# Inverse norms of a local attention layer: a power on GpSimd replaced by Ln and Exp on ScalarE

## The chip, the cores and the metric

The kernel runs on one core of a Trainium2 chip. The metric is the device time of one execution in microseconds. A core has five engines that take their instructions in order, each from its own queue, and meet only at semaphores: TensorE (PE), VectorE (DVE), ScalarE (ACT), GpSimd (POOL) and SyncE (SP, which here only starts DMAs).

## The reference

The program is one transformer-like block over a tensor of 4 batches x 1024 tokens x 128 channels: a modulated layer norm, a global attention with 16 heads, a second modulated layer norm, and then two layers, each of a local attention with 8 heads and a gated MLP. Only the local attention matters here:

```python
def l2norm(t):
    return t / jnp.clip(jnp.linalg.norm(t, axis=-1, keepdims=True), 1e-12)
...
q, k, v = jnp.split(shift_token(x) @ wqkv, 3, axis=-1)   # to 8 heads of 64
q = l2norm(q) * qs
k = l2norm(k) * ksc
q, k = rotary_xpos(q, k)
o = local_attention(q, k, v)       # softmax over a window of 64 and the one before
x = x + o @ wo
```

For every token and head the kernel therefore needs the inverse norm of q and of k, 16 numbers per token: one over the square root of the sum of 64 squares, with the sum held at 1e-24 or more.

## The kernel before

The global attention and the layer norms take the first 1,600 us or so and are not touched. `add_local_attention` runs twice, once for each layer, and works through 32 tiles of 128 tokens. Tokens lie in the partitions, channels along the free axis. Inside, each engine has a prologue that brings three tiles in flight and then a loop (`Fori`, 8 rounds of X = 4 tiles) in which tile t is finished while tiles t+1 to t+4 are prepared. The order on each engine is written out by hand; nothing reorders it. For one turn t of the loop:

- DVE: `rotate(t+3)` (adds the cosine and sine parts of the rotated q and k, in `t1`), `reciprocal(0, t)` (of the sums of the softmax, even heads), `normalise_k(t+3)` (multiplies k by its inverse norms; waits for `r_ready`), `maxima(0, t+1)` (row maxima from PSUM, then times q's inverse norm into `nm`), `reciprocal(1, t)`, `add_to_z(t-1)`, `split_tile(t+5)` (a CAST and a subtraction, the high and low part of the next input), `maxima(1, t+1)`, `squares(t+4)` (the sum of squares `ss`, then the clip), `turn_cos(t+4)`.
- POOL: `norms(t+3)` (the power), `normalise(0, t)` and `normalise(1, t)` (the probabilities in `pb` times the reciprocals, one instruction each), `turn_sin(t+4)` (two instructions, L1369 and L1370).
- ACT: `exps(0, t)` (four Exp with the maxima as bias and q's inverse norm `r` as scale), `take_oT(t+1)`, `exps(1, t)`, `copy_qk(t+4)`, `square(t+4)`, `take_v`, `take_pT(0, t)`, `take_pT(1, t)`, `take_qT(t+3)`, `take_kT(t+3)`.
- PE: `project_qk`, `project_v`, `scores(0, t+1)`, `turn_probs(0, t)` (waits for `normalise(0, t)`), `product` (the output projection of tile t-1), `scores(1, t+1)`, `turn_probs(1, t)`, the two transposes `turn(0)` and `turn(1)` of tile t+3, `outputs(t)`.

The inverse norms `r` have two users: DVE in `normalise_k` and `maxima`, and ACT as the scale of the Exps. They are made on POOL, from the clipped sums `ss` and a constant tile `nhalf` of -0.5:

```python
def norms(x, count):                       # in the block of gpsimd, L1354
    pool.wait_ge(ss_ready, count)
    pool.tensor_tensor(r[:, x % X, :], ss[:, :], nhalf[:, :], ALU.pow).then_inc(r_ready, 1)
```

ScalarE has no Ln in this kernel. Its prologue ends with an Exp of one column (`warm`, L1243), ahead of which the load of Exp's table stands.

Of the kernel before, what the change touches and what calls it, by code (L numbers as in the profile page):

```python
# [8 lines left out]
ALU = mybir.AluOpType  # L9
ACT = mybir.ActivationFunctionType  # L10
# [3 lines left out]
P = 128  # L14
# [6 lines left out]
LH, LD = 8, 64  # L21
# [19 lines left out]
@contextmanager  # L41
def semaphores(nc, suffix=""):

    held = []

    def sem(name):
        held.append(nc.alloc_semaphore(name=name + suffix))
        return held[-1]
    yield sem
    nc.clear_and_free_semaphores(held)  # L50
    nc.all_engine_barrier()
# [918 lines left out]
def add_local_attention(nc, m, layer):  # L970
# [6 lines left out]
    NT, X = B * TILES, 4  # L977
# [3 lines left out]
    with ExitStack() as ctx:  # L981
        sb = lambda n, s, d=F32: ctx.enter_context(nc.sbuf_tensor(f"{n}_l{layer}", s, d))
        ps = lambda n, s=(P, CH): ctx.enter_context(nc.psum_tensor(f"{n}_l{layer}", list(s), F32))
        sem = ctx.enter_context(semaphores(nc, f"_l{layer}"))
# [5 lines left out]
        t2 = sb("t2", [P, 2, CH])  # L990
        sq = sb("sq", [P, 2, CH])
        ss = sb("ss", [P, 2 * LH])
        nhalf = sb("nhalf", [P, 2 * LH])
        r = sb("r", [P, X, 2 * LH])
        qT = sb("qT", [P, NP, P])
        kT = sb("kT", [P, NP, HALO + X * P])
# [6 lines left out]
        rs = sb("rs", [P, 2, NP])  # L1003
        pT = sb("pT", [P, 2, CH])
        oT = sb("oT", [P, NP, P])
        warm = sb("warm", [P, 1])
        qk_ps = ps("qk_ps", (P, 2, CH))
        s_ps = ps("s_ps", (P, 2, CH))
        v_ps, ta_ps, tb_ps, o_ps = ps("v_ps"), ps("ta_ps"), ps("tb_ps"), ps("o_ps")

        ready = sem("lready")
        zt_hi, zt_ready = sem("zt_hi"), sem("zt_ready")
        qk_ready, qk_copied, sq_ready, summed, ss_ready, r_ready = (
            sem("qk_ready"), sem("qk_copied"), sem("sq_ready"), sem("summed"), sem("ss_ready"), sem("r_ready"))
        cos_done, sin_done, turned, rot_ready = sem("cos_done"), sem("sin_done"), sem("turned"), sem("rot_ready")
        v_ready, v_copied = sem("v_ready"), sem("v_copied")
        v_shifted = [sem(f"v{x}_shifted") for x in range(X)]
# [33 lines left out]
        @block.sync  # L1051
        def _(sp):
            def shift_v(x):

                sp.dma_start(vs[64:P, x % X, :], v[0:64, x % X, :]).then_inc(v_shifted[x % X], 16)
                sp.dma_start(vs[0:64, (x + 1) % X, :], v[64:P, x % X, :]).then_inc(v_shifted[x % X], 16)

            sp.wait_ge(ready, 2)
            for x in range(3):
                sp.wait_ge(v_copied, x + 1)  # L1060
                shift_v(x)
            with sp.Fori(0, NIT) as it:
                for x in range(X):
                    sp.wait_ge(oT_ready, it * X + x + 2)
                    shift_v(x + 3)
            for x in range(X):
                sp.wait_ge(v_shifted[x], 32 * (NIT + (1 if x < 3 else 0)))
# [118 lines left out]
        @block.scalar  # L1186
        def _(act):
            def exps(e, t, ring):
                act.wait_ge(nm_ready[e], t + 1)
                for q in range(NP):  # L1190
                    h = 2 * q + e
                    ins = act.activation(pb[:, e, q, :], s_ps[:, e, P * q:P * q + P], ACT.Exp,  # L1192
                                         bias=nm[:, e, q:q + 1], scale=r[:, ring, h:h + 1],
                                         accum_out=sums[:, e, q:q + 1])
                ins.then_inc(exp_done[e], 1)

            def copy_qk(count, ring):
                act.wait_ge(qk_ready, count)
                act.activation(qk[:, ring, :, :], qk_ps[:, :, :], ACT.Copy).then_inc(qk_copied, 1)

            def square(count, ring):
                act.wait_ge(qk_copied, count)
                act.activation(sq[:, :, :], qk[:, ring, :, :], ACT.Square).then_inc(sq_ready, 1)

            def take_v(count, x):
                act.wait_ge(v_ready, count)
                act.activation(v[:, x % X, :], v_ps[:, :], ACT.Copy).then_inc(v_copied, 1)

            def take_qT(count):
                act.wait_ge(tq_ready, count)  # L1210
                act.activation(qT[:, :, :].rearrange("p q t -> p (q t)"), ta_ps[:, :], ACT.Copy).then_inc(qT_ready, 1)

            def take_kT(count, x):
                act.wait_ge(tk_ready, count)
                at = HALO + P * (x % X)
                act.activation(kT[:, :, at:at + P], tb_ps[:, :].rearrange("p (q t) -> p q t", q=NP), ACT.Copy)\
                   .then_inc(kT_ready, 1)

            def take_pT(e, t):
                act.wait_ge(pt_ready[e], t + 1)  # L1220
                act.activation(pT[:, e, :], (ta_ps, tb_ps)[e][:, :], ACT.Copy).then_inc(pt_copied[e], 1)

            def take_oT(count):
                act.wait_ge(o_ready, count)
                act.activation(oT[:, :, :].rearrange("p q t -> p (q t)"), o_ps[:, :], ACT.Copy).then_inc(oT_ready, 1)

            act.wait_ge(ready, 2)
            copy_qk(1, 0)
            square(1, 0)
            take_v(1, 0)  # L1230
            copy_qk(2, 1)
            take_v(2, 1)
            act.wait_ge(summed, 1)
            square(2, 1)
            take_qT(1)
            take_kT(1, 0)
            copy_qk(3, 0)
            take_v(3, 2)
            take_qT(2)
            take_kT(2, 1)  # L1240
            act.wait_ge(summed, 2)
            square(3, 0)
            act.activation(warm[:, :], nhalf[:, 0:1], ACT.Exp)  # L1243
            with act.Fori(0, NIT) as it:
                for x in range(X):
                    t = it * X + x
                    exps(0, t, x)
                    take_oT(t + 1)
                    exps(1, t, x)
                    copy_qk(t + 4, (x + 1) % 2)  # L1250
                    act.wait_ge(summed, t + 3)
                    square(t + 4, (x + 1) % 2)
                    take_v(t + 4, x + 3)
                    take_pT(0, t)
                    take_pT(1, t)
                    take_qT(t + 3)
                    take_kT(t + 3, x + 2)
            take_oT(NT + 1)

        @block.vector  # L1260
        def _(dve):
            def split_tile(off, ring, count):
                z = m.Z[:, bass.ds(off, P)] if not isinstance(off, int) else m.Z[:, off:off + P]
                dve.tensor_copy(zt[:, ring, 0, :], z).then_inc(zt_hi, 1)
                dve.wait_ge(zt_hi, count)
                dve.tensor_tensor(zt[:, ring, 1, :], z, zt[:, ring, 0, :].bitcast(F32), ALU.subtract).then_inc(zt_ready, 1)
# [45 lines left out]

            split_tile(0, 0, 1)
            split_tile(P, 1, 2)
            dve.memset(nhalf[:, :], -0.5)
            dve.memset(o_ps[:, :], 0.0)
            dve.memset(vs[0:64, 0, :], 0.0)
            dve.memset(kT[:, :, 0:HALO], 0.0).then_inc(ready, 1)
# [16 lines left out]
            with dve.Fori(0, NIT) as it:  # L1335
                for x in range(X):
                    t = it * X + x
# [13 lines left out]

        @block.gpsimd
        def _(pool):
            def norms(x, count):  # L1354

                pool.wait_ge(ss_ready, count)
                pool.tensor_tensor(r[:, x % X, :], ss[:, :], nhalf[:, :], ALU.pow).then_inc(r_ready, 1)  # L1357

            def normalise(e, t):
                pool.wait_ge(rs_ready[e], t + 1)  # L1360
                p = pb[:, e, :, :]
                pool.tensor_tensor(p, p, rs[:, e, :].unsqueeze(2).broadcast_to([P, NP, P]), ALU.mult).then_inc(pn_ready[e], 1)  # L1362

            def turn_sin(T, ring):

                q = qk[:, ring, :, :].rearrange("p n (h d) -> p n h d", d=LD)
                o = t2[:, :, :].rearrange("p n (h d) -> p n h d", d=LD)
                lo, hi = slice(0, LD // 2), slice(LD // 2, LD)
                pool.tensor_tensor(o[:, :, :, lo], q[:, :, :, hi], table(1, T, lo), ALU.mult)  # L1369
                pool.tensor_tensor(o[:, :, :, hi], q[:, :, :, lo], table(1, T, hi), ALU.mult).then_inc(sin_done, 1)  # L1370


            pool.sem_inc(o_ready, 1)
            pool.sem_inc(ready, 1)
            pool.wait_ge(ready, 2)
            pool.wait_ge(qk_copied, 1)
            turn_sin(0, 0)
            norms(0, 1)
            pool.wait_ge(turned, 1)
            pool.wait_ge(qk_copied, 2)  # L1380
            turn_sin(1, 1)
            norms(1, 2)
            pool.wait_ge(turned, 2)
            pool.wait_ge(qk_copied, 3)
            turn_sin(2, 0)
            with pool.Fori(0, NIT) as it:
                for x in range(X):
                    t = it * X + x
                    norms(x + 2, t + 3)
                    normalise(0, t)  # L1390
                    normalise(1, t)
                    pool.wait_ge(qk_copied, t + 4)
                    pool.wait_ge(turned, t + 3)
                    turn_sin(tile_in_batch(it, x + 3), (x + 1) % 2)
# [245 lines left out]
```

## Time and profile before

| | |
|---|---|
| median of 3 runs | 2700.01 us (2695.78 to 2701.06) |
| profiled execution | 2698.83 us, its span 2697.1 us |
| busy share of the span | PE 88%, DVE 77%, ACT 60%, POOL 54% |
| mean granted TensorE clock | 0.923 of full speed |
| power on GpSimd (L1357) | 68 instructions, 264.5 us busy |

The span is the time from the first to the last instruction. Busy is the time in which an engine carries out an instruction of its own; waiting, branching and starting DMAs do not count. "Idle before" is the time in which an engine stood still just ahead of an instruction, with the instruction of another engine that ended it. The local attention of the first layer runs from about 1,620 to 2,046 us of the span, that of the second from about 2,150 to 2,578 us.

### The profile page before, as it was taken

The numbers are of one execution on the slowest core, as the hardware profiler recorded it, in microseconds if no ns is written. First come the engines' busy times: TensorE is split into PE (matmuls) and PEld (weight loads), VectorE is DVE, ScalarE is ACT, GpSimd is POOL, SyncE is SP. The second block draws the span as 40 slices with busy tenths as digits, with TensorE's granted clock in tenths as the row PEclk, the third lists the DMA queues.
The fourth block names the chain that finished last, engine by engine and source line by source line (L and its number), as shares of the span: only waits on it lengthen the run. The fifth ranks groups of instructions, "written<-read, shape, count | busy, mean of one in ns | idle before, by whom it ended". The sixth has DMA issues, their size and how long they took to land. (4 is left out here: it accounts for less than half of the span.)

```text
span 2697.1 us, 50329 instructions
## 1 busy us (share of the span) xinstructions
PE 2375.4 (88%) x14875; PEld 1791.6 (66%) x14875; DVE 2076.0 (77%) x3297; ACT 1614.2 (60%) x3762; POOL 1449.4 (54%) x971
## 2 busy tenths in 40 slices
PE   5599999999999999999999947788887978888877
PEld 2377777777777777777777715666663556666634
DVE  4488888888888888888888856777776577777755
ACT  2266666666666666666666615767674267767732
POOL 3255555555555555555555536666663066666620
PEclk9599999999999999999999968988887978888879
DMA  4000000000000010000100020101000010100000
GB/s 151 26 18 22 29 22 29 22 29 22 29 22 29 22 33 23 28 29 22 30 21 30 22 86 20 24 19 23 20 19 12 0 24 20 23 19 22 21 8 31
DMA packets 53093, 74.18 MB, mean 28 GB/s; under 512 B 24426, under 2 KB 31516, under 8 KB 52484
## 3 DMA queue, kind: packets, MB, share of 16 engines
q1 hardware_dynamic: 53060, 73.78, 9.4%
q8 instruction: 16, 0.26, 0.0%
q14 instruction: 17, 0.14, 0.0%
HBM read 48.32 MB, written 6.55 MB: 20 GB/s over the span
## 5 line engine op out<-in xcount | busy, mean ns | idle before, releaser
L707 ACT ACTIVATE p<-st 128x512 f32<-128x512 f32 (+3 forms) x769 | 376.8, 490 | 469.2 <-PE st L585 382.7
L773 DVE TENSOR_REDUCE mxp<-sm 128x1 f32<-128x512 f32 (+3 forms) x780 | 405.0, 550 | 120.6 <-PE sm L566 98.2
L849 POOL TENSOR_TENSOR pl<-p,ph 128x512 fp32r<-128x512 f32 (+1 forms) x256 | 293.9, 1148 | 347.4 <-ACT ph L709 325.4
L789 DVE TENSOR_TENSOR pl<-p,ph 128x512 fp32r<-128x512 f32 (+3 forms) x512 | 418.4, 833 | 18.2 <-ACT ph L709 16.0
L709 ACT ACTIVATE ph<-st 128x512 fp32r<-128x512 f32 (+3 forms) x769 | 374.1, 486 | 0.0
L1357 POOL TENSOR_TENSOR r_l<-ss_l,nhalf_l 128x16 f32<-128x16 f32 x68 | 264.5, 3889 | 163.7 <-DVE ss_l L1280 163.4
L597 PE MATMUL po<-ph,vh 128*128 128x512 f32 (+3 forms) x769 | 312.3, 406 | 0.0
L864 POOL TENSOR_TENSOR ql<-qf,qh 96x512 fp32r<-96x512 f32 x132 | 183.1, 1387 | 206.3 <-ACT qh L698 206.3
L600 PE MATMUL po<-pl,vh 128*128 128x512 f32 (+3 forms) x769 | 273.5, 356 | 9.4 <-DVE pl L789 9.4
L563 PE MATMUL sm<-kh,qh 96*128 96x512 f32 (+3 forms) x780 | 272.0, 399 | 1.1 <-DVE mxp L773 1.1
L581 PE MATMUL st<-qh,kh 97*128 97x512 f32 (+3 forms) x769 | 267.8, 348 | 2.7 <-DMA qh<-mrow 2.7
L582 PE MATMUL st<-ql,kh 96*128 96x512 f32 (+3 forms) x769 | 268.6, 349 | 0.0
L583 PE MATMUL st<-qh,kl 96*128 96x512 f32 (+3 forms) x769 | 267.1, 347 | 0.0
L598 PE MATMUL po<-ph,vl 128*128 128x512 f32 (+3 forms) x769 | 264.9, 345 | 0.0
L858 POOL TENSOR_TENSOR qf<-qf,qt 32x512 f32<-32x512 f32 x132 | 180.4, 1367 | 98.6 <-DVE qf L756 84.2
L1192 ACT ACTIVATE pb_l<-s_ps_l,nm_l,r_l 128x128 f32<-128x128 f32 x512 | 228.9, 476 | 0.0
L1362 POOL TENSOR_TENSOR pb_l<-pb_l,rs_l 128x512 f32<-128x512 f32 x128 | 132.7, 1037 | 97.4 <-DVE rs_l L1304 97.4
L1291 DVE TENSOR_TENSOR t_l<-t_l,r_l 128x512 f32<-128x512 f32 x68 | 99.3, 1461 | 107.5 <-POOL r_l L1357 107.5
L600 PEld LDWEIGHTS po<-pl,vh 128*128 128x128 f32 x769 | 145.2, 189 | 47.8 <-DVE pl L789 29.4
L598 PEld LDWEIGHTS po<-ph,vl 128*128 128x128 f32 x769 | 146.3, 190 | 32.7 <-issue 15.3
L597 PEld LDWEIGHTS po<-ph,vh 128*128 128x128 f32 x769 | 147.9, 192 | 29.4 <-issue 15.3
L871 POOL TENSOR_TENSOR ot<-ou,rb 64x1024 f32<-64x1024 f32 x65 | 155.3, 2389 | 22.2 <-DMA rb<-denominators 11.3
(187 smaller groups left out, 5985.1 us busy)
## 6 DMA issues: line engine op xcount, KB each, us to landing
vs_l<-v_l SPq DMA_DIRECT2D x140, 128.0 KB, 2.3
wts<-split_weights SPq DMA_DIRECT2D x34, 512.0 KB, 3.7
rb<-denominators SPq DMA_DIRECT2D x64, 256.0 KB, 3.4
split_weights<-whl SPq DMA_DIRECT2D x2, 2048.0 KB, 7.0
wo<-in_wo_dram SPq DMA_DIRECT2D x34, 64.0 KB, 1.7
X<-in_xT_dram SPq DMA_DIRECT2D x1, 2048.0 KB
tab_of<-in_rot_dram SPq DMA_DIRECT2D x2, 1024.0 KB
out_dram<-X SPq DMA_DIRECT2D x4, 512.0 KB
```

What stands on the lines that cost most here:

```text
L563: mm = pe.matmul(out[:, 0:w], qh[slot][0:96, P * t:P * t + P], kh[slot][0:96, k0:k0 + w], start=True, stop=not diag)
L581: pe.matmul(out[:, 0:w], kh[slot][0:97, k], qh[slot][0:97, x], start=True, stop=False)
L582: pe.matmul(out[:, 0:w], kh[slot][0:96, k], ql[slot][0:96, x], start=False, stop=False)
L583: mm = pe.matmul(out[:, 0:w], kl[slot][0:96, k], qh[slot][0:96, x], start=False, stop=j < 4 * c)
L597: pe.matmul(out, hi, ph[:, s % 3, 0:w], start=(j == 0), stop=False)
L598: pe.matmul(out, lo, ph[:, s % 3, 0:w], start=False, stop=False)
L600: pe.matmul(out, hi, pl[:, s % 3, 0:w], start=False, stop=(j == 4 * c + 3)).then_inc(pv_done, 1)
L707: act.activation(p32[:, s % 3, 0:w], st[s % 2][:, 0:w], ACT.Exp)
L709: act.activation(ph[:, s % 3, 0:w], st[s % 2][:, 0:w], ACT.Exp).then_inc(pt_ready, 1)
L773: dve.tensor_reduce(mxp[:, par, p:p + 1], sm[p % 2][:, 0:PIECES[p][2]], AX.X, ALU.max).then_inc(mx_done, 1)
L789: dve.tensor_tensor(pl[:, s % 3, 0:w], p32[:, s % 3, 0:w], ph[:, s % 3, 0:w].bitcast(F32), ALU.subtract)\
L849: pool.tensor_tensor(pl[:, s % 3, 0:w], p32[:, s % 3, 0:w], ph[:, s % 3, 0:w].bitcast(F32), ALU.subtract)\
```

## The change

The power leaves GpSimd. ScalarE gets a `norms` of its own, two instructions on tiles of 128x16: the logarithm of the clipped sums into a new tile `lg`, and, after a wait on a new semaphore, an Exp with scale -0.5 into `r`. In ScalarE's loop it stands between `exps(0, t)` and `take_oT(t+1)`. The set of tables that ScalarE is to use is named once at the head of its block. The Exp of one column, the constant tile and its memset go. ScalarE's three waits on `summed`, which kept `square` from overwriting `sq` too early, go too: `norms` waits on `ss_ready`, which comes later than `summed`.

```diff
+            def norms(x, count):
+                act.wait_ge(ss_ready, count)
+                act.activation(lg[:, :], ss[:, :], ACT.Ln).then_inc(lg_ready, 1)
+                act.wait_ge(lg_ready, count)
+                act.activation(r[:, x % X, :], lg[:, :], ACT.Exp, scale=-0.5).then_inc(r_ready, 1)
...
+            act.preload_act_table_set("natural_log_exp_and_others")
             act.wait_ge(ready, 2)
             copy_qk(1, 0)
             square(1, 0)
             take_v(1, 0)
             copy_qk(2, 1)
             take_v(2, 1)
-            act.wait_ge(summed, 1)
+            norms(0, 1)
             square(2, 1)
             take_qT(1)
             take_kT(1, 0)
+            norms(1, 2)
             copy_qk(3, 0)
             take_v(3, 2)
             take_qT(2)
             take_kT(2, 1)
-            act.wait_ge(summed, 2)
             square(3, 0)
-            act.activation(warm[:, :], nhalf[:, 0:1], ACT.Exp)
             with act.Fori(0, NIT) as it:
                 for x in range(X):
                     t = it * X + x
                     exps(0, t, x)
+                    norms(x + 2, t + 3)
                     take_oT(t + 1)
                     exps(1, t, x)
                     copy_qk(t + 4, (x + 1) % 2)
-                    act.wait_ge(summed, t + 3)
                     square(t + 4, (x + 1) % 2)
...
-            dve.memset(nhalf[:, :], -0.5)
...
-            def norms(x, count):
-
-                pool.wait_ge(ss_ready, count)
-                pool.tensor_tensor(r[:, x % X, :], ss[:, :], nhalf[:, :], ALU.pow).then_inc(r_ready, 1)
...
             turn_sin(0, 0)
-            norms(0, 1)
...
             turn_sin(1, 1)
-            norms(1, 2)
...
                     t = it * X + x
-                    norms(x + 2, t + 3)
                     normalise(0, t)
                     normalise(1, t)
```

## Rows read from the trace of the kernel before

**Rows 1.** The page: busy shares, and the costliest GpSimd group (busy, mean | idle before).

```profile
PE 2375.4 (88%) x14875; PEld 1791.6 (66%) x14875; DVE 2076.0 (77%) x3297; ACT 1614.2 (60%) x3762; POOL 1449.4 (54%) x971
...
L1357 POOL TENSOR_TENSOR r_l<-ss_l,nhalf_l 128x16 f32<-128x16 f32 x68 | 264.5, 3889 | 163.7 <-DVE ss_l L1280 163.4
```

**Rows 2.** Loops, prologues: us, busy of PE, PEld, DVE, ACT, POOL, PEclk, DMA, GB/s.

```profile
1649.90:2045.40 395.50, 329.21 (x3169) 257.34 (x3168) 305.72 (x489) 278.73 (x769) 268.62 (x160) 0.89 0.09 21
2181.70:2575.50 393.80, 333.54 (x3129) 260.86 (x3131) 304.46 (x488) 278.34 (x768) 268.48 (x160) 0.87 0.09 21
1625.00:1649.90 24.90, 16.06 (x80) 11.90 (x79) 17.61 (x21) 11.56 (x16) 17.09 (x8) 0.77 0.14 33
2157.00:2181.70 24.70, 14.41 (x78) 10.92 (x77) 17.77 (x21) 10.76 (x16) 17.05 (x8) 0.79 0.14 33
```

**Rows 3.** Waits in the first loop: us in total, times, longest.

```profile
POOL r_l L1357 <- DVE ss_l L1280: 79.5, 32, 3.4
...
DVE t_l L1291 <- POOL r_l L1357: 48.5, 32, 1.5
```

**Rows 4.** GpSimd's timeline, one turn of the loop: start, us, what [idle before].

```profile
1810.19 3.96 POOL L1357 TENSOR_TENSOR r_l<-ss_l,nhalf_l 128x16 f32<-128x16 f32 x1 [2.52 <-DVE ss_l L1280]
1814.12 1.03 POOL L1362 TENSOR_TENSOR pb_l<-pb_l,rs_l 128x512 f32<-128x512 f32 x1
1816.67 1.04 POOL L1362 TENSOR_TENSOR pb_l<-pb_l,rs_l 128x512 f32<-128x512 f32 x1 [1.52 <-DVE rs_l L1304]
...
1818.88 1.28 POOL L1370 TENSOR_TENSOR t_l<-qk_l,tab_of 128x512 f32<-128x512 f32 x1
1822.91 3.87 POOL L1357 TENSOR_TENSOR r_l<-ss_l,nhalf_l 128x16 f32<-128x16 f32 x1 [2.74 <-DVE ss_l L1280]
```

**Rows 5.** VectorE's timeline, the same turn.

```profile
1812.57 0.17 DVE L1304 RECIPROCAL rs_l<-sums_l 128x4 f32<-128x4 f32 x1
1814.26 1.45 DVE L1291 TENSOR_TENSOR t_l<-t_l,r_l 128x512 f32<-128x512 f32 x1 [1.51 <-POOL r_l L1357]
...
1816.42 0.17 DVE L1304 RECIPROCAL rs_l<-sums_l 128x4 f32<-128x4 f32 x1
...
1820.28 0.29 DVE L1266 TENSOR_TENSOR zt_l<-Z,zt_l 128x128 fp32r<-128x128 f32 x1
...
1822.66 0.17 DVE L1280 TENSOR_SCALAR ss_l<-ss_l 128x16 f32<-128x16 f32 x1
...
1825.20 0.17 DVE L1304 RECIPROCAL rs_l<-sums_l 128x4 f32<-128x4 f32 x1
```

**Rows 6.** Timelines of the first prologue, VectorE and GpSimd.

```profile
1626.23 1.23 DVE L1271 TENSOR_TENSOR t_l<-qk_l,tab_of 128x1024 f32<-128x1024 f32 x1 [4.14 <-ACT qk_l L1199]
...
1634.05 1.67 DVE L1291 TENSOR_TENSOR t_l<-t_l,r_l 128x512 f32<-128x512 f32 x1 [2.88 <-POOL r_l L1357]
...
1626.34 2.27 POOL L1369 TENSOR_TENSOR t_l<-qk_l,tab_of 128x512 f32<-128x512 f32 x1 [17.59 <-ACT qk_l L1199]
```

**Rows 7.** ScalarE's timeline: the end of the first prologue.

```profile
1647.10 1.06 ACT L1203 ACTIVATE sq_l<-qk_l 128x1024 f32<-128x1024 f32 x1
1648.17 1.28 ACT L1243 ACT_TABLE_LOAD   x1
1649.47 0.20 ACT L1243 ACTIVATE warm_l<-nhalf_l 128x1 f32<-128x1 f32 x1
```

**Rows 8.** Timelines of TensorE and ScalarE around two turns of the loop.

```profile
1815.21 1.11 PE L1102 MATMUL ta_ps_l<-ident,pb_l 128*128 128x128 f32 x4 [3.18 <-POOL pb_l L1362]
...
1827.84 0.66 PE L1102 MATMUL ta_ps_l<-ident,pb_l 128*128 128x128 f32 x4 [1.83 <-POOL pb_l L1362]
...
1823.68 0.61 ACT L1225 ACTIVATE oT_l<-o_ps_l 128x512 f32<-128x512 f32 x1
1825.90 1.07 ACT L1199 ACTIVATE qk_l<-qk_ps_l 128x1024 f32<-128x1024 f32 x1
...
1837.47 0.61 ACT L1225 ACTIVATE oT_l<-o_ps_l 128x512 f32<-128x512 f32 x1
```

More of the change, by code:

```diff
@@ L992, in add_local_attention @@
         ss = sb("ss", [P, 2 * LH])
-        nhalf = sb("nhalf", [P, 2 * LH])
+        lg = sb("lg", [P, 2 * LH])
         r = sb("r", [P, X, 2 * LH])
@@ L1005, in add_local_attention @@
         oT = sb("oT", [P, NP, P])
-        warm = sb("warm", [P, 1])
         qk_ps = ps("qk_ps", (P, 2, CH))
@@ L1012, in add_local_attention @@
         zt_hi, zt_ready = sem("zt_hi"), sem("zt_ready")
-        qk_ready, qk_copied, sq_ready, summed, ss_ready, r_ready = (
-            sem("qk_ready"), sem("qk_copied"), sem("sq_ready"), sem("summed"), sem("ss_ready"), sem("r_ready"))
+        qk_ready, qk_copied, sq_ready, summed, ss_ready, lg_ready, r_ready = (
+            sem("qk_ready"), sem("qk_copied"), sem("sq_ready"), sem("summed"), sem("ss_ready"), sem("lg_ready"), sem("r_ready"))
         cos_done, sin_done, turned, rot_ready = sem("cos_done"), sem("sin_done"), sem("turned"), sem("rot_ready")
```

## The prediction

> **What bounds the kernel now.** I began with the page. TensorE is busy for 88% of the span, so over the whole program it is the engine nearest to its limit; GpSimd, from which work is taken, is busy for only 54% [rows 1]. An average over stages says little about one of them, so I cut out the stretches that the change touches. The two loops take 395.5 and 393.8 us for 32 tiles each: 789.3 us, or 12.33 us a tile. In them no engine is near its limit: TensorE is busy for 10.4 us of a tile, DVE for 9.5, ACT for 8.7, POOL for 8.4 [rows 2]. So a chain through several engines sets the pace, and the waits say where to look: POOL waits 79.5 us for `ss` from DVE ahead of its power, and DVE waits 48.5 us in 32 tiles, 1.51 us each time, for the power's result [rows 3]. Two engines that wait in turn for one another, with the power in between, are the mark of a cycle.
>
> The timelines confirm it for one turn. Follow it from power to power. The power takes 1810.19 to 1814.15 [rows 4]. `normalise_k` starts at 1814.26, and behind it in DVE's queue are `maxima(0)` and the second `reciprocal`, which starts at 1816.42 [rows 5]. That releases `normalise(1)` on POOL at 1816.67, and the two halves of `turn_sin` follow until 1820.16 [rows 4]. The split on DVE ends at 1820.57, then come `maxima(1)` and `squares`, with the clip at 1822.66 to 1822.83 [rows 5], and the next power starts at 1822.91 [rows 4]. No gap in this walk is over 0.25 us, and its length is the period of the turn, 12.72 us.
>
> Two places in it need a word. `normalise_k` (512 elements) takes 1.45 us, longer than the 1.23 us of a `turn_cos` with 1024 elements: it starts 0.14 us behind `normalise(0)`, which ends at 1815.15, and ends 0.56 us after that [rows 4, 5, 6]. DVE's instructions with two inputs in SBUF stand still while POOL works on big tiles; the one that starts first goes first. The reverse is in the prologue: DVE starts `turn_cos` at 1626.23 and takes its usual 1.23 us, POOL starts L1369 at 1626.34 and takes 2.27 us, where its twin L1370 takes 1.28 [rows 4, 6]. The split, which I follow to POOL's end, is held in the same way.
>
> **The Trainium skill on that.** SBUF — State Buffer, "Who interferes with whom", says the same as a rule: the port pair that VectorE and GpSimd share is locked for a whole instruction by whoever comes first, and a VectorE instruction with two SBUF inputs contends with a GpSimd one that reads. By that rule the order of `normalise_k` and `normalise(0)` may turn round with this change. The rows alone say it too, so the sum below does not need the page.
>
> **The change, part by part.**
>
> *The power goes (68 times, 3.89 us on POOL [rows 1]).* What is late next for `normalise_k`? DVE reaches it right after `rotate` and the first `reciprocal`. The latter started at 1812.57, where `normalise_k` then stood until 1814.26 [rows 5]; free of its wait it starts within the reciprocal's 0.17 us, some 0.1 us behind its start. The wait of 1.51 us goes whole, if `r` is there (below). On POOL `normalise(0)`, which stood behind the power, can start 0.25 us after the reciprocal, as `normalise(1)` does at 1816.67 after 1816.42.
>
> *The lock turns round.* DVE now comes to the port 0.1 us after the reciprocal, POOL 0.25 us after it. DVE goes first, as in the prologue, and `normalise_k` takes about 0.6 us (1.45 less the 0.89 from its start to POOL's end, plus a little). `normalise(0)` is then held until 0.7 us after the reciprocal and ends 1.75 after it. The product of the maxima with `r` waits for that in its turn, and the second reciprocal starts about 1.95 us after the first. Today it is 1816.42 - 1812.57 = 3.85 us. From the second reciprocal to the next first one it takes today 1825.20 - 1816.42 = 8.78 us [rows 5], all of it POOL's `normalise(1)` and `turn_sin` and then DVE's work without a wait, and nothing of it changes. Sum: 1.95 + 8.78 = 10.7 us; where the split is caught by the lock in its second half rather than its first it is up to 0.3 shorter: 10.5 us. If POOL went first all the same, 3.85 - 1.51 = 2.34 and a sum of 11.1, or 10.8 by the mean tile (12.33 - 1.51).
>
> *Ln and Exp come to ScalarE.* The trace has no Ln, and no activation of 128x16. Bounds: 0.20 us for one column (L1243) and 1.06 us for 1024 (the Square) [rows 7]. The straight line between them gives 0.21 us for 16 columns; I take 0.25 us each and 0.1 for the wait between them, 0.6 us together, as 16 is next to one. The ends for the pair are 0.4 and 2.2 us. They are ready to run when `exps(0)` ends. In the turn shown that is 1823.68, and the clip is done at 1822.83, so `r` is there by 1824.3; DVE wants it at 1825.3. The margin is 1.0 us; at the upper end of 2.2 us `r` would be 0.6 us late, 38 us over 64 tiles, and the time 2625 us. What stands behind them on ScalarE is `take_oT`, `exps(1)`, `copy_qk`, `square`. `exps(1)` now ends at 1825.90 [rows 8], with 0.6 us more at 1826.5; its user, the second reciprocal, is then at 1825.20 + 1.95 = 1827.15. `copy_qk` ends at 1827.6 and `turn_sin` wants it at 1828.4. All are covered by 0.6 us or more. If that cover were gone, each tenth of a microsecond would cost 6.4 us over 64 tiles.
>
> *Does ScalarE reload its tables?* The load of Exp's table takes 1.28 us [rows 7]. If Ln and Exp, with the Copies and Squares between, share one set, it is loaded once in each layer, under the 17 us and more in which the prologue is idle on the other engines; and the load and the Exp of one column at the prologue's end go. I take no load in the loop. ScalarE: Activation LUTs, "Table sets: the hidden batching unit", of the Trainium skill, has a set that holds both exp and ln. The same page ("What ACT_TABLE_LOAD costs") adds a drain of 1.38 us to a load; here the Square ends at 1648.16, the load runs from 1648.17 and the next activation starts at 1649.47 [rows 7], so no drain is to be seen.
>
> *TensorE.* `turn_probs(0)` follows `normalise(0)`. From its start to the end of the next `exps(0)` (there `take_oT` starts) it takes 1823.68 - 1815.21 = 8.47 us, and 1837.47 - 1827.84 = 9.63 in the next tile [rows 8], whose stretch had the lower clock (the loops' mean is 0.89 and 0.87 [rows 2]). With `normalise(0)` ending 1.75 us after the reciprocal and 0.25 us of hand-overs, this loop through TensorE closes in 10.5 and 11.65 us. So TensorE's path is just hidden in the common tile and becomes the bound in the slow kind. How many are of that kind I can only estimate: made of full and half clock alone, a mean of 0.88 holds half clock for (1 - 0.88) / 0.5 = 24% of the time, so one tile in four. The gap ahead of `turn_probs(0)` shrinks (3.18 and 1.83 us today, about 1.3 then), so I expect the clock to be no lower than now, perhaps higher.
>
> *The sum.* Three tiles in four at 10.55 and one at 11.65 give 10.8; with none of the slow kind, 10.55. I take 10.75. Loops: 64 x (12.33 - 10.75) = 101 us less. Prologues: four powers on the path, each with 2.88 us of DVE waiting after `rotate` [rows 6], while Ln and Exp fit beside `rotate`, which has the 1024 elements of `turn_cos` (1.23 us): 11.5 us less. The removed waits on `summed`, the memset and the new wait hide. From the profiled execution's 2698.8: 2698.8 - 101 - 11.5 = 2586; the median of the runs is 1.2 us above it, so 2587 us.
>
> **The rivals.**
>
> 1. *POOL keeps the port first.* For it: today it is so in every tile. Against it: today POOL is let go 0.1 us before DVE by the power's end, in future DVE is there already. Period 10.85 to 11.1: 2698.8 - (79 to 95) - 11.5, about 2592 to 2608 us.
> 2. *The path through TensorE and ScalarE binds in every tile.* For it: it closes in 11.65 us in the tile with the low clock, and Ln and Exp stand in ScalarE's queue. It needs 1.2 GHz nearly throughout. Period 11.65: 64 x 0.68 = 44 us less and the prologues' 11.5: 2644 us.
> 3. *Tables are reloaded in the loop, and it is slower.* Place: ScalarE, one load ahead of Ln and one ahead of Exp in every tile. Price: 2 x 1.28 with 0.1 each to start, and the 0.6 of the instructions, 3.4 us. ScalarE's 8.7 us become 12.1; with the waits for the two transposes' copies (0.3 us and up) and the tiles at the low clock the period is 12.5 to 12.8: 11 to 30 us more in the loops, nothing from the prologues, where 3.4 takes the place of 3.9. About 2720 us. It decides from some 3.2 us for the pair. The drain by the Trainium skill, in the page named above, would add 2.8 us a tile; the rows do not bear it out.
> 4. *Nothing is gained, as something else of the same length stands behind the power.* The DVE walk of rows 5 leaves no room for it: 2700 us.
>
> **How the numbers follow.** Chances: the forecast (DVE first, 10.5 to 10.95 us) 0.55, rival 1 0.2, rival 2 0.15, rival 3 0.06, rival 4 0.02; 0.02 for more than the forecast. The forecast's own range is 10.5 (2568 us) to 10.95 (2599 us). The whole range holds it and rival 1, and ends at the 2625 us of the upper end of Ln and Exp, short of rival 2: 2568 to 2625. A measurement of this kernel tells about 0.2%, 5 us. Faster by more than that 0.92, within it 0.02, slower 0.06.
>
> **What would show it.** Right: no wait of DVE for `r` ahead of `normalise_k`; that instruction near 0.6 us, and `normalise(0)` nearer to 1.5 than to 1.04; loops of about 344 us each; one table load ahead of each local attention; Ln and Exp near 0.25 us. Wrong: table loads between the Exps; `normalise_k` still at 1.45 us (rival 1); DVE idle ahead of the first reciprocal for `exps(0)` in most tiles (rival 2), or ahead of `normalise_k` for the Exp of the norms, which would mean that my margin of 1.0 us on ScalarE does not exist.

## The result, and the profile after

The changed kernel takes 2585.71 us (median of 4 runs, 2585.10 to 2586.31) against 2698.57 us on the same chip (2695.78 to 2701.06): a ratio of 0.9582, 95% interval 0.9565 to 0.9599, 113 us less. The prediction was 2587 us. The profiled execution has a span of 2584.5 us, 112.6 less than before.

The two loops first (from the first `reciprocal(0)` to the last `reciprocal(1)` in each, which is some 31 turns, where [rows 2] has all 32), with the columns of [rows 2]:

```profile
1649.03:1977.70 328.67, 280.91 (x3038) 223.03 (x3069) 260.47 (x478) 279.15 (x811) 155.66 (x125) 0.98 0.11 25
2119.80:2455.00 335.20, 289.11 (x3038) 228.99 (x3069) 263.65 (x478) 280.55 (x812) 154.25 (x125) 0.96 0.11 24
```

From `reciprocal(0)` to `reciprocal(0)` a turn took 12.36 and 12.31 us on average in the two layers; now it takes 10.55 and 10.76 us (31 intervals each). That is 104.3 us. The way from the first `turn_cos` to the first `reciprocal(0)` went from 25.93 to 22.10 us and from 26.48 to 22.35: 8.0 us. Together 112.3 of 112.6 us: all of the difference lies in the local attention. Between the same two instructions of the kernel before (387.1 us of the first loop) GpSimd was busy for 263 us and ScalarE for 273; now it is 156 and 279 us. The granted clock of TensorE rose from 0.89 and 0.87 to 0.98 and 0.96.

What the waits of [rows 3] have become, in the first loop:

```profile
POOL pb_l L1361 <- DVE rs_l L1309: 175.0, 62, 7.5
DVE Z L1315 <- PE o_ps_l L1123: 55.0, 31, 3.3
...
ACT lg_l L1206 <- DVE ss_l L1285: 0.4, 2, 0.2
```

VectorE's 48.5 us of waiting for `r` are gone, ScalarE's Ln hardly ever waits for `ss`, and the idle time is now GpSimd's own, ahead of `normalise(0)`. VectorE's longest wait is now that for TensorE's product, 1.8 us in each turn, ahead of `add_to_z` (L1315).

The tables are loaded once ahead of each of the two local attentions, and not once in their loops; the first of the two:

```profile
1620.29 1.28 ACT L1232 ACT_TABLE_LOAD   x1 [27.31 <-PEq L51]
```

One common turn on VectorE, to be held against [rows 5]:

```profile
1797.57 0.17 DVE L1309 RECIPROCAL rs_l<-sums_l 128x4 f32<-128x4 f32 x1
1797.68 0.69 DVE L1296 TENSOR_TENSOR t_l<-t_l,r_l 128x512 f32<-128x512 f32 x1
1798.29 0.68 DVE L1301 TENSOR_REDUCE mx_l<-s_ps_l 128x4 f32<-128x512 f32 x1
1799.01 0.28 DVE L1305 TENSOR_TENSOR nm_l<-mx_l,r_l 128x4 f32<-128x4 f32 x1
1799.21 0.17 DVE L1309 RECIPROCAL rs_l<-sums_l 128x4 f32<-128x4 f32 x1
1801.02 0.59 DVE L1315 TENSOR_TENSOR Z<-Z,o_ps_l 64x128 f32 x2 [1.64 <-PE o_ps_l L1123]
...
1807.97 0.17 DVE L1309 RECIPROCAL rs_l<-sums_l 128x4 f32<-128x4 f32 x1
```

and on GpSimd, against [rows 4]:

```profile
1797.81 1.46 POOL L1361 TENSOR_TENSOR pb_l<-pb_l,rs_l 128x512 f32<-128x512 f32 x1 [5.28 <-DVE rs_l L1309]
1799.46 1.04 POOL L1361 TENSOR_TENSOR pb_l<-pb_l,rs_l 128x512 f32<-128x512 f32 x1 [0.18 <-DVE rs_l L1309]
```

`normalise_k` starts 0.11 us after the reciprocal, with no wait, and takes 0.69 us in place of 1.45. `normalise(0)` starts after it, is held and takes 1.46 in place of 1.03 us. The lock has turned round. The product of maxima and `r` (L1305) is held to GpSimd's end at 1799.27, 0.28 us for an instruction that takes 0.16 unhindered. From reciprocal to reciprocal it is 1.64 us where it was 3.85; from the second to the next first one 8.76 us where it was 8.78 [rows 5]. The turn: 10.40 us.

ScalarE in the same turn, with Ln and Exp between the last Exp of `exps(0)` and `take_oT`:

```profile
1795.88 0.23 ACT L1206 ACTIVATE lg_l<-ss_l 128x16 f32<-128x16 f32 x1
1796.14 0.22 ACT L1208 ACTIVATE r_l<-lg_l 128x16 f32<-128x16 f32 x1
1796.27 0.58 ACT L1230 ACTIVATE oT_l<-o_ps_l 128x512 f32<-128x512 f32 x1
```

They delay the queue by 0.39 us, and `r` is there at 1796.36, 1.3 us before `normalise_k`. Not every turn is like that one. Three neighbouring turns of the second layer, with the granted clock third from the right, and VectorE at the end of the second of them:

```profile
2204.21:2214.90 10.69, 9.43 (x110) 7.58 (x111) 8.09 (x16) 9.45 (x29) 4.96 (x4) 1.00 0.11 25
2214.90:2226.33 11.43, 10.08 (x86) 8.08 (x83) 7.93 (x16) 7.32 (x20) 4.94 (x4) 0.70 0.10 23
2226.33:2238.34 12.01, 11.27 (x120) 8.60 (x120) 10.29 (x17) 11.33 (x36) 4.54 (x4) 1.00 0.12 26
```

```profile
2226.33 0.18 DVE L1309 RECIPROCAL rs_l<-sums_l 128x4 f32<-128x4 f32 x1 [0.56 <-ACT pb_l L1191]
2226.75 1.42 DVE L1296 TENSOR_TENSOR t_l<-t_l,r_l 128x512 f32<-128x512 f32 x1 [0.24 <-ACT r_l L1208]
2228.81 0.69 DVE L1301 TENSOR_REDUCE mx_l<-s_ps_l 128x4 f32<-128x512 f32 x1 [0.63 <-PE s_ps_l L1092]
```

At a clock of 0.70 TensorE's path is late: `reciprocal(0)` waits 0.56 us for `exps(0)`, and behind it `normalise_k` waits 0.24 us for the Exp of the norms. It then starts 0.42 us after the reciprocal, too late for the port, and takes 1.42 us. The clock of that turn costs time in the next as well: 12.01 us at full clock. Of 62 turns 12 were longer than 10.9 us; three of these are first turns of a layer.

### The profile page after: what moved, and what is told of

Read it like the earlier page. It is cut to its first block and busy times, and to the rows that moved or that the text cites. A ratio compares the mean times of both kernels' runs of the same rounds, so it can differ in the third digit from the quotient of the medians.

```text
span 2584.5 us, 50243 instructions
## 1 busy us (share of the span) xinstructions
PE 2298.2 (89%) x14809; PEld 1737.5 (67%) x14875; DVE 2006.8 (78%) x3295; ACT 1633.3 (63%) x3896; POOL 1213.9 (47%) x903
## 5 line engine op out<-in xcount | busy, mean ns | idle before, releaser
L1361 POOL TENSOR_TENSOR pb_l<-pb_l,rs_l 128x512 f32<-128x512 f32 x128 | 158.8, 1240 | 369.1 <-DVE rs_l L1309 369.1
L871 POOL TENSOR_TENSOR ot<-ou,rb 64x1024 f32<-64x1024 f32 x65 | 155.1, 2386 | 21.8 <-POOL pl L849 11.1
L563 PEld LDWEIGHTS sm<-kh,qh 96*128 96x128 f32 x780 | 154.2, 199 | 15.6 <-DVE mxp L773 3.7
L1092 PE MATMUL s_ps_l<-kT_l,qT_l 64*64 64x128 f32 x2112 | 151.0, 284 | 14.1 <-issue 10.8
```

The lines of the kernel that those rows point to most:

```text
L563: mm = pe.matmul(out[:, 0:w], qh[slot][0:96, P * t:P * t + P], kh[slot][0:96, k0:k0 + w], start=True, stop=not diag)
```

## The experiments

All are edits of the changed kernel. Ratios are to runs of the kernel before on the same chip.

**The power stays, its result unused.** On constant tiles, so the output is unchanged.

```diff
+            def unused_power(count):
+                pool.wait_ge(ss_ready, count)
+                pool.tensor_tensor(spare[:, :], base[:, :], nhalf[:, :], ALU.pow)
...
                 for x in range(X):
                     t = it * X + x
+                    unused_power(t + 3)
                     normalise(0, t)
```

> The changed kernel with the power still on GpSimd at its old place in the loop (32 in each layer, on constant tiles), its result unused. My theory (the cycle ran through normalise_k's wait for the result, and what GpSimd's own queue adds is the smaller part): VectorE does not wait, normalise_k takes 0.69 us unhindered, but normalise(0) starts only at the power's end, some 1.35 us late; through normalise(1), queued behind it, and turn_sin the turn grows by about 0.7 us: 64 x 0.7 = 45 us more than the changed kernel, about 2630 us. Rival (the gain is GpSimd's freed time as such): all of the gain goes, about 2698 us. Rival (only the wait counted): 2586 us.

Measured: 2667.33 us, ratio to the kernel before 0.9879 (0.9862 to 0.9895). Neither of the simple readings holds. To take VectorE's wait for `r` away without freeing GpSimd's queue is worth 33 us, of which some 23 us lie in the loops; the rest is that of the prologues, where this edit puts no power. To free the queue as well is worth 81 us more. My own 2630 was 37 us too low, and the loops show the reason: turns of 11.98 and 11.94 us with the lower clock.

```profile
1649.50:2021.00 371.50, 318.36 (x3016) 253.11 (x3047) 261.22 (x474) 280.06 (x800) 259.73 (x156) 0.86 0.09 21
2165.50:2535.70 370.20, 315.70 (x3038) 250.47 (x3069) 257.02 (x475) 281.90 (x809) 259.77 (x156) 0.88 0.09 22
```

**The same with work for TensorE's gap.** TensorE stands idle ahead of `turn_probs(0)` until `normalise(0)` is done. To tell the queue from the clock, eight transposes with unused results go into that gap, the power still in place:

```diff
+                    for _ in range(8):
+                        pe.transpose(ta_ps[:, 0:P], pT[:, 0, 0:P], m.ident[:, :])
                     pe.wait_ge(pn_ready[0], t + 1)
                     turn_probs(0)
```

> The changed kernel with the unused power on GpSimd (as in the run that took 2667 us) and eight unused transposes on TensorE ahead of turn_probs(0). That run was 37 us above the 2630 us I had expected, with turns of 12.0 us in place of 11.1. If the excess is the lower clock (0.86 and 0.88 of full speed in its loops), which comes with TensorE's longer gap, it goes with a fuller TensorE: about 2630 us. Rival (normalise(0) is late and TensorE's path binds at full clock too): 2667 us.

Measured: 2622.96 us (0.9724, 0.9709 to 0.9739). With more work on TensorE the kernel is 44 us faster. In two stretches of its loops:

```profile
1650.00:2000.00 350.00, 309.57 (x3307) 247.02 (x3335) 267.73 (x478) 279.83 (x816) 262.33 (x156) 1.00 0.10 23
2140.00:2480.00 340.00, 299.70 (x3198) 238.98 (x3230) 258.26 (x464) 272.05 (x796) 254.53 (x151) 1.00 0.10 23
```

The clock is 1.00 and the turn 11.20 us on average in both layers, close to the 11.1 of the chain that I had walked (10.4 and the 0.7 by which `normalise(1)` is late behind `normalise(0)`). So the excess of the run before was the clock's.

**Work for TensorE's gap, without the power.** The same edit with `range(4)`.

> The changed kernel with four more transposes (unused results) on TensorE in the gap ahead of turn_probs(0), 0.5 to 0.9 us of a gap of 1.1 on average. The changed kernel has turns of 11.4 to 12.3 us among those of 10.2 to 10.7. My theory (those are turns with the lower clock, and a fuller TensorE has fewer): the clock in the loops rises and up to 15 us are saved, 2571 to 2586 us. Rival (the long turns come of something else, or the gaps do not set the clock): 2586 us or a few more where the filler delays turn_probs(0).

Measured: 2573.43 us (2572.97 to 2573.73, 5 runs; 0.9533, 0.9520 to 0.9546), 12 us less than the changed kernel. In both loops:

```profile
1651.00:1976.80 325.80, 295.59 (x3163) 233.52 (x3193) 259.80 (x478) 278.85 (x811) 155.78 (x125) 0.99 0.11 25
2118.60:2444.70 326.10, 296.65 (x3163) 233.67 (x3193) 259.05 (x479) 278.98 (x811) 155.78 (x125) 0.99 0.11 25
```

After the first two turns of a layer none is longer than 10.69 us; the means are 10.46 in both layers. The long turns of the changed kernel behind these first two, nine of 62, were those of the clock. Against this run the power in GpSimd's queue costs, near full clock, 2622.96 - 2573.43 = 49.5 us, near the 45 I had put on it; the other 32 of the 81 us go with the clock. The kernel before was not run with such work for TensorE, so it is not measured how much of its 113 us more is clock.

**More activations on ScalarE.** One pair and three pairs of further Exps ahead of the one that makes `r`, results unused:

```diff
                 act.wait_ge(lg_ready, count)
+                act.activation(sp[:, 0, :], lg[:, :], ACT.Exp, scale=-0.5)
+                act.activation(sp[:, 1, :], lg[:, :], ACT.Exp, scale=-0.5)
                 act.activation(r[:, x % X, :], lg[:, :], ACT.Exp, scale=-0.5).then_inc(r_ready, 1)
```

> The changed kernel with two more Exps of 128x16 on ScalarE between Ln and Exp, results unused: 0.45 us more of ScalarE ahead of the inverse norms and of exps(1) in each turn. My theory (both are covered, by 1.3 us ahead of normalise_k and 0.7 us ahead of the second reciprocal): 0 to 8 us more, 2586 to 2594 us. Rival (ScalarE's queue is on the path): 64 x 0.45 = 29 us more, 2615 us.

> The same with six more Exps, 1.35 us a turn. My theory: the cover of 0.7 us ahead of the second reciprocal is used up and the rest shows, 64 x 0.65 = 42 us more than the changed kernel, about 2628 us. Rival (all of it on the path): 86 us more, 2672 us. Rival (ScalarE does not matter): 2586 us.

Measured: 2587.01 us (0.9577, 0.9556 to 0.9599) and 2593.98 us (0.9604, 0.9588 to 0.9621). One pair costs nothing that can be told. Three cost about 8 us, less than I expected, as one further Exp takes the queue only 0.1 us, not 0.22:

```profile
1803.72 0.22 ACT L1209 ACTIVATE sp_l<-lg_l 128x16 f32<-128x16 f32 x1
1803.85 0.20 ACT L1210 ACTIVATE sp_l<-lg_l 128x16 f32<-128x16 f32 x1
...
1804.38 0.20 ACT L1215 ACTIVATE r_l<-lg_l 128x16 f32<-128x16 f32 x1
1804.48 0.57 ACT L1237 ACTIVATE oT_l<-o_ps_l 128x512 f32<-128x512 f32 x1
```

That is 0.6 us a turn, inside the cover of 0.7 us ahead of the second reciprocal. Most common turns are as long as before (10.2 and 10.4 us); one in four grew from some 10.65 to 10.8 us, and 21 of 62 are now over 10.9 us, for 12, at a granted clock of 0.93 and 0.96. ScalarE is nearly covered in the common turn, as predicted.

**No named set of tables.**

```diff
-            act.preload_act_table_set("natural_log_exp_and_others")
```

> The changed kernel without the line that names the set of tables. My rival 3 of the prediction, made real: if Ln and Exp are then served from different sets, two loads of 1.28 us in each turn, ScalarE's turn about 12.2 us of work, the loops at 12.3 to 12.8 us a tile: 2700 to 2730 us, about the time before the change. With a drain of 1.38 us at each load, as the Trainium skill has it (ScalarE: Activation LUTs), it would be some 15 us a tile and over 2850 us. If the common set is found all the same: 2586 us.

Measured: 2670.22 us (0.9891, 0.9875 to 0.9908). Both loads are there in every turn:

```profile
1804.26 1.28 ACT L1206 ACT_TABLE_LOAD   x1
1805.56 0.21 ACT L1206 ACTIVATE lg_l<-ss_l 128x16 f32<-128x16 f32 x1
1805.79 1.28 ACT L1208 ACT_TABLE_LOAD   x1
1807.09 0.22 ACT L1208 ACTIVATE r_l<-lg_l 128x16 f32<-128x16 f32 x1
```

ScalarE is busy for 355.8 of 371.5 us in the first loop and sets the pace, 12.02 and 11.96 us a turn. The line is worth 84 us. But the kernel is 1.1% faster than before all the same: my rival 3 had its mechanism right and its sign wrong. It had 12.1 us of work a turn and added 0.4 to 0.7 for waits and the clock. The waits were right: ScalarE is idle for 0.5 us of a turn, and the clock in these loops is 0.97 and 0.99. The work is what I had too high: it is 11.5 us. The two loads, Ln and Exp take 3.05 us from end to end where I had 3.4, and ScalarE's busy time grew by 2.8 us a turn. There is no gap at a load beyond the load itself (the Ln ends at 1805.77). ScalarE: Activation LUTs of the Trainium skill, "What ACT_TABLE_LOAD costs", adds a drain of about 1.38 us to a load; between two activations here it does not show.

**Who comes first to the port.** Three small reciprocals between `reciprocal(0)` and `normalise_k`, and, as the control, the same three ahead of `reciprocal(0)`:

```diff
                     reciprocal(0, t)
+                    for k in range(3):
+                        dve.reciprocal(tiny[:, k, :], sums[:, 0, :])
                     normalise_k(x + 2, t + 3)
```

> The changed kernel with three reciprocals of 128x4 (unused results, some 0.09 us each) on VectorE between reciprocal(0) and normalise_k, in each turn of the loop. My theory (whoever starts first holds the port): GpSimd, which starts normalise(0) 0.24 us after the reciprocal, now comes first; normalise_k is held to its end and takes 1.4 us or so instead of 0.69, normalise(0) goes back from 1.46 to 1.04, and the turn grows by 0.96 us: 61 us more than the changed kernel, about 2647 us. Rival (no lock; the small instructions just add up): 64 x 0.27 = 17 us more, 2603 us.

> The control: the same three reciprocals ahead of reciprocal(0), on a constant tile. They lengthen VectorE's chain by the same 0.27 us, but leave the order at the port as it is. Both theories: 17 us more than the changed kernel, about 2603 us. If VectorE's chain were not the bound: 2586 us.

Measured: 2591.93 us (0.9603, 0.9588 to 0.9617) and 2590.95 us (0.9596, 0.9581 to 0.9610), no difference: the expected flip did not come. (Each small reciprocal lengthened the common turn by 0.04 us only.) `normalise_k` still went first, though its record starts 0.03 us after GpSimd's:

```profile
1818.13 0.27 DVE L1346 RECIPROCAL tiny_l<-sums_l 128x4 f32<-128x4 f32 x3
1818.32 0.66 DVE L1297 TENSOR_TENSOR t_l<-t_l,r_l 128x512 f32<-128x512 f32 x1
```

```profile
1818.29 1.59 POOL L1364 TENSOR_TENSOR pb_l<-pb_l,rs_l 128x512 f32<-128x512 f32 x1 [5.22 <-DVE rs_l L1310]
```

The delay was too short. So again with seven, in both places:

> The changed kernel with seven reciprocals of 128x4 (unused results; three of them took 0.19 us) between reciprocal(0) and normalise_k: VectorE comes to the port about 0.55 us after the reciprocal's start, GpSimd 0.25 us after it. My theory (the first to start holds the port): normalise_k now is held to the end of normalise(0) and takes about 1.3 us, normalise(0) 1.04; the second reciprocal starts 2.6 us after the first instead of 1.64: 0.96 x 64 = 61 us more, 2647 us, 33 us above its control. Rival (the order at the port does not matter): 28 us more, 2614 us, as its control.

> The control: the same seven reciprocals ahead of reciprocal(0), on a constant tile. normalise_k stays at 0.69 us. Both theories: 0.44 x 64 = 28 us more than the changed kernel if VectorE's chain is the bound in every turn, less where long turns hide it: 2600 to 2614 us.

Measured: 2604.63 us (0.9651, 0.9636 to 0.9665) and 2638.60 us (0.9776, 0.9761 to 0.9791). The mechanism is shown by the records of the first, where `normalise_k` starts 0.28 us after GpSimd:

```profile
1819.56 1.30 DVE L1297 TENSOR_TENSOR t_l<-t_l,r_l 128x512 f32<-128x512 f32 x1
```

```profile
1819.28 1.04 POOL L1364 TENSOR_TENSOR pb_l<-pb_l,rs_l 128x512 f32<-128x512 f32 x1 [5.22 <-DVE rs_l L1310]
```

Now GpSimd is unhindered (1.04 us) and VectorE held (1.30 us, the median of all 68); in the control it is 0.66 for VectorE and 1.40 for GpSimd. The second reciprocal starts 2.55 us after the first, as I had it, against 1.56 in the control. But the times came out against both theories: the control is 34 us the slower, where I expected it 33 us the faster. So the order at this port is shown as a mechanism, and what it costs in time is not.

Two things stand in between. One is a second hold further down the turn. Of the 62 turns of the run with GpSimd first 15 take only 10.1 to 10.3 us, all others 11.05 or more. GpSimd and VectorE in a turn of 10.07 us (the first two rows) and in one of 11.06 us:

```profile
2174.81 1.28 POOL L1371 TENSOR_TENSOR t_l<-qk_l,tab_of 128x512 f32<-128x512 f32 x1
2174.97 1.26 DVE L1272 TENSOR_TENSOR zt_l<-Z,zt_l 128x128 fp32r<-128x128 f32 x1
...
2197.28 1.27 POOL L1372 TENSOR_TENSOR t_l<-qk_l,tab_of 128x512 f32<-128x512 f32 x1
2197.45 1.25 DVE L1272 TENSOR_TENSOR zt_l<-Z,zt_l 128x128 fp32r<-128x128 f32 x1
```

The subtraction of the split is held by the first half of `turn_sin` in the one and by the second half in the other, and so ends one instruction of GpSimd later. Up to there GpSimd keeps the same times in both turns; what differs is when VectorE has TensorE's product for `add_to_z`, ahead of the split: it waits 0.32 us for it in the one and 0.98 us in the other. The kernel before has ten such turns, of 11.4 to 11.6 us, where the others take 12.2 or more; the changed kernel has none. An edit that brings the product forward was not run.

The other is the clock. The control has short turns of 10.6 to 10.9 us, but its TensorE runs at 0.88 and 0.90 and it has turns of up to 12.9 us; the first runs at 0.91 and 0.94. Why the one keeps its clock better than the other stays open. One reason is likely but not tried: when GpSimd goes first, `turn_probs(0)` starts 0.3 us earlier after the reciprocal, so TensorE's gap is shorter.

**The square of the prologue earlier.**

```diff
             take_v(3, 2)
+            square(3, 0)
             take_qT(2)
             take_kT(2, 1)
-            square(3, 0)
```

> The changed kernel with square(3, 0) of ScalarE's prologue moved ahead of take_qT(2) and take_kT(2). VectorE waits 1.75 us for it ahead of squares(3) in the first prologue. My theory (this wait is why the prologues gave less than 11.5 us): it goes, and each layer starts its loop up to 1.8 us earlier: 3.5 us less, 2582 us. Rival (exps(0, 0), or scores, is as late): no difference, 2586 us.

Measured: 2584.60 us (2578.13 to 2586.97, 5 runs; 0.9571, 0.9558 to 0.9584): not to be told from the changed kernel. The trace shows the wait gone:

```profile
1643.66 0.16 DVE L1305 TENSOR_TENSOR nm_l<-mx_l,r_l 128x4 f32<-128x4 f32 x1
1643.74 1.21 DVE L1282 TENSOR_REDUCE ss_l<-sq_l 128x16 f32<-128x1024 f32 x1
```

The first loop starts 1.6 us earlier, but its mean turn is 10.71 us instead of 10.55, with more of the long turns, at a clock of 0.96 for 0.98: the clock's scatter is as large as the effect.

**The next link of the chain: the cosine on GpSimd.** (The first hunk is in VectorE's loop, the second in GpSimd's. The helper is two products of 128x512 from `qk` and the table into `t1`, the second with `then_inc(cos_done, 1)`.)

```diff
-                    turn_cos(tile_in_batch(it, x + 3), t + 4, (x + 1) % 2)
...
                     turn_sin(tile_in_batch(it, x + 3), (x + 1) % 2)
+                    pool.wait_ge(tk_ready, t + 2)
+                    turn_cos(tile_in_batch(it, x + 3), (x + 1) % 2)
```

> The changed kernel with turn_cos of the loop moved from VectorE to GpSimd, behind turn_sin, as two instructions of 128x512. My theory (in a common turn the bound is the chain VectorE - normalise(1) - turn_sin - VectorE, and GpSimd now stands idle for 5.2 us of a turn): 1.25 us leave the chain, the cosine ends 5.1 us after turn_sin began, 0.2 us after VectorE's clip, and the path through TensorE binds next, at about 9.5 us a turn: 64 x 1.0 = 64 us less, about 2522 us. Rival (TensorE's path binds already, or GpSimd's longer hold of the port delays VectorE by as much): 2586 us or more.

Measured: 2554.14 us (2551.47 to 2555.43, 5 runs; 0.9465, 0.9452 to 0.9478): 32 us less than the changed kernel and the fastest of all, half of what I expected. One turn in four takes 9.37 to 9.43 us, the other three 10.3 to 10.5. The turn from 1813.61 to the reciprocal after it shows where the rest went, VectorE first and then GpSimd:

```profile
1817.51 0.58 DVE L1315 TENSOR_TENSOR Z<-Z,o_ps_l 64x128 f32 x2 [2.09 <-PE o_ps_l L1123]
1818.19 0.90 DVE L1269 CAST zt_l<-Z 128x128 fp32r x1
1819.12 1.25 DVE L1271 TENSOR_TENSOR zt_l<-Z,zt_l 128x128 fp32r<-128x128 f32 x1
```

```profile
1817.71 1.29 POOL L1375 TENSOR_TENSOR t_l<-qk_l,tab_of 128x512 f32<-128x512 f32 x1
1818.94 1.28 POOL L1361 TENSOR_TENSOR t_l<-qk_l,tab_of 128x512 f32<-128x512 f32 x1
```

The first half of the split is held by `turn_sin` and the second by the first half of the cosine. Ahead of the edit GpSimd stood still there. So the split ends one GpSimd instruction later, and most of the 1.25 us taken from the chain is given back in two turns of four. In one more of the four TensorE is late as well: the second reciprocal starts 2.5 us after the first instead of 1.65, as VectorE waits 0.9 us for the scores ahead of its maxima. Together with the work for TensorE's gap it was not run.

## Why the prediction was right, and where it was off

**The chain.** Right. The cycle through the power was the bound, and its walk gave the turn: without the wait, and with the port's order turned round, I had 10.55 us for the common turn and it is 10.42 (10.20, 10.43, 10.41 and 10.63 in rotation).

**The lock.** Right in kind for `normalise_k` and `normalise(0)`: `normalise_k` 0.69 us for 0.6, `normalise(0)` 1.46 for 1.5, no held `normalise_k` except in turns that are late. The step from the first to the second reciprocal was 1.64 us where I had 1.95, the largest error in the common turn: GpSimd was done 0.05 us sooner than I had it, and the reciprocal's record begins before that of the short product ahead of it ends, where I had put one behind the other with a tenth for each. SBUF — State Buffer of the Trainium skill, "Who interferes with whom", has the rule that the first to come holds the port for its whole instruction. It held in these traces, with the reserve that the records of two engines order them only to within some hundredths of a microsecond. Two things I had too simply. What is held in the split of [rows 5] is its CAST, which has one input, so a second input is not needed for a hold:

```profile
1818.94 1.30 DVE L1264 CAST zt_l<-Z 128x128 fp32r x1
```

The same CAST takes 0.23 us at 1620.33 of the changed kernel, where GpSimd is idle. And I gave 0.3 us to the question of which part of the split is held by the second half of `turn_sin`; that the split can also be through with the first half, for 1.0 us less, was not in my sum.

**Ln and Exp.** 0.48 us from the start of one to the end of the other, for 0.6. The margin of 1.0 us was 1.3. The cover held under one pair more, and under three.

**TensorE's path.** Right as a mechanism, off in size. The long turns exist and but for the first ones of a layer are the clock's, as the run with the filler shows. I had one turn in four at 11.65 us; there are 12 of 62 over 10.9, at up to 12.3. That the share came so near is partly luck: I had worked it out from a clock of 0.88, and the clock that came, 0.98 and 0.96, would by the same working have given 4 turns of 62. With the common turn 0.13 us shorter than forecast the mean came to 10.66 for 10.75: the loops gave 104 us over 62 turns, for 101 over 64. (The lower end of my range, 10.5 us a turn, is 2570 us by its own sum, not 2568.)

**The prologues.** Too large: 8.0 us for 11.5. The wait of 2.88 us ahead of each `normalise_k` went. But the start of each loop is also held by `squares(3)`, for which VectorE now waits 1.75 us on ScalarE's `square(3, 0)`, which stands behind two copies of transposes that TensorE delivers late:

```profile
1645.30 1.22 DVE L1282 TENSOR_REDUCE ss_l<-sq_l 128x16 f32<-128x1024 f32 x1 [1.75 <-ACT sq_l L1202]
```

Twice 1.75 us is the 3.5 that were missing. I had costed the wait that goes and not asked in the prologue what is late next.

**What the prediction got right for less than the full reason.** I put down the gain to 1.51 us of waiting and a bit of lock. The run with the power left in place, without that wait, gave only 33 us, prologues included. The waiting instruction was one of two users of the same event: `normalise(0)` stood behind the power as well, and TensorE's path behind that. My sum had both, since I moved `normalise(0)` forward too, so the number was right; had I taken the idle time of [rows 3] alone for the gain, 97 us for both loops, it would have been about right by accident. And rival 3, my case for "slower", turned out faster than the kernel before: the 0.06 that I gave to slower had no working mechanism behind it.

## What to carry to other kernels

A wait in a profile names one instruction that is late; the engine it waits for has a queue, and what stands behind the slow instruction there can be worth more than the wait. Walk the cycle until it closes with no gap, then take the link out and walk it again with everything that was behind it on both engines, prologue included. When GpSimd and VectorE both work on SBUF, look at who starts first: an instruction that takes twice as long here as its like elsewhere in the trace is held, and a change of a few tenths of a microsecond can move the hold to the other engine; work moved to an idle GpSimd can find the port's price there.

## What was not expected of the hardware

TensorE's granted clock is a term of its own in a loop that is not bound by TensorE. Four unused transposes in a gap of about 1.1 us took the loops from 0.98 and 0.96 to 0.99 and saved 12 us; eight in a longer gap took them from 0.86 and 0.88 to 1.00 and saved 44 us. The loads of ScalarE's tables cost 1.28 us each and no more, in 62 records of the first loop as well as in single ones.
